# Message buckets of 256 rows in place of 248, read back over all 128 lanes

**Profiler page.** How to read it: one execution, slowest core, us unless ns; L and a number is a source line. 1 busy time by engine, 2 the same in 40 slices (tenths; PEclk the granted TensorE clock), 3 DMA queues, 4 the chain that set the end, 5 groups by cost and what they waited for, 6 DMA issues and landing times. The chain is left out here.

```text
span 3850.0 us, 72981 instructions
## 1 busy us (share of the span) xinstructions
PE 2335.2 (61%) x25909; PEld 2006.4 (52%) x25909; DVE 2371.0 (62%) x5223; ACT 1353.5 (35%) x2720; POOL 2015.9 (52%) x1792
## 2 busy tenths in 40 slices
PE   6924778777777778777777777777323332333330
PEld 5823566666666666666666666666322222233330
DVE  9964777877777777777777778778312222222224
ACT  7942444444444444444444444445200000000000
POOL 7247877777777777777777777774000000000002
PEclk8656888888888888888888888888666666666665
DMA  8042344444444444444444444444122222222220
GB/s 282 14 123 57 104 119 129 116 120 118 118 118 120 116 119 126 113 119 121 118 118 118 119 118 118 118 118 122 65 104 108 108 108 108 108 108 108 108 96 12
DMA packets 159013, 429.11 MB, mean 111 GB/s; under 512 B 83484, under 2 KB 83484, under 8 KB 139100
## 3 DMA queue, kind: packets, MB, share of 16 engines
q0 software_dynamic: 67888, 194.98, 18.2%
q1 hardware_dynamic: 87716, 223.07, 16.8%
q10 hardware_dynamic: 3004, 5.90, 0.4%
HBM read 287.85 MB, written 135.96 MB: 110 GB/s over the span
## 5 line engine op out<-in xcount | busy, mean ns | idle before, releaser
L652 POOL DMA_INDIRECT slot<-table,gidx x1616 | 1780.4, 1102 | 611.1 <-issue 601.1
L751 PE MATMUL route<-parts,oh_r 128*128 128x148 bf16 x11312 | 836.8, 236 | 3.2 <-DVE parts L1093 3.0
L751 PEld LDWEIGHTS route<-parts,oh_r 128*128 128x128 bf16 x11312 | 790.1, 102 | 83.0 <-issue 60.1
L1411 PE MATMUL acc<-rows,onehot 124*128 124x147 bf16 x2856 | 297.6, 290 | 729.4 <-issue 652.5
L1395 DVE TENSOR_TENSOR onehot<-count,mine 124x7168 bf16<-124x7168 bf16 x51 | 198.5, 3892 | 787.6 <-ACT mine L1376 787.6
L1411 PEld LDWEIGHTS acc<-rows,onehot 124*128 124x128 bf16 x2856 | 291.5, 157 | 735.5 <-issue 735.5
L981 DVE TENSOR_SCALAR oh_r<-iota_r,spot 128x896 bf16<-128x896 f16 x1616 | 613.1, 449 | 60.6 <-PE route L751 60.5
L804 ACT ACTIVATE routed<-route 128x444 bf16<-128x444 f32 (+1 forms) x1010 | 507.8, 513 | 272.7 <-PE route L751 253.7
L1487 POOL TENSOR_TENSOR x_bet<-base,bet 128x2448 f32<-128x2448 f32 x1 | 5.3, 5334 | 1025.7 <-POOLq L1353 1025.7
L767 PE MATMUL pwin<-slot,oh_d 128*128 128x144 bf16 x1616 | 173.8, 282 | 446.1 <-DMA slot<-table,gidx 414.5
L767 PEld LDWEIGHTS pwin<-slot,oh_d 128*128 128x128 bf16 x1616 | 152.2, 156 | 471.2 <-issue 390.8
(11 more groups left out here) (218 smaller groups left out, 3040.2 us busy)
## 6 DMA issues: line engine op xcount, KB each, us to landing
rows<-perm SPq DMA_DIRECT2D x51, 2007.2 KB
oh_t<-dst_row SPq DMA_DIRECT2D x101, 512.0 KB
attr<-in_edge_attr SPq DMA_DIRECT2D x101, 320.0 KB
slot<-table,gidx POOLq DMA_INDIRECT x1616
perm<-zeros SPq DMA_DIRECT2D x53, 388.5 KB
table<-tab SPq DMA_DIRECT2D x3, 676.0 KB, 5.5
weight_t<-weights SPq DMA_DIRECT2D x101, 8.0 KB
perm<-routed,sidx POOLq DMA_INDIRECT x101, 5.4
```

The source lines that it names most:

```text
L652: e.indirect_dma_start(out=slot[:, s, g, :], out_offset=None, in_=table0, in_offset=bass.IndirectOffsetOnAxis(ap=gidx[:, s, g:g + 1], axis ...
L751: mm = e.matmul(route[:, (NPH * m + phase) % 2, RC * (j - a):RC * (j - a + 1)], oh_r[:, c, slot_of, :], parts[:, s % 2, c, :], start=(c == ...
L1411: mm = e.matmul(acc[:, b % 2, 0:3 * MW], onehot[0:TP, b % 2, :, c], rows[0:TP, b % RS, c, 0:3 * MW], start=(c == 0), stop=(c == COLS - 1))
```

**Old kernel.**

- median of 3 runs: 3856.54 us (3850.14 to 3861.76)
- the profiled execution's own time: 3851.91 us
- its span in the trace: 3850.0 us
- loads of the buckets in the last large part: 51, of 2007.2 KB each, issued from 2749.9 to 3699.5 us
- window 3000 to 3100 us: DMA busy share, rate: 0.25, 108 GB/s
- the same window: busy PE / DVE / ACT: 29.09 / 23.83 / 2.89 us of 100
- the same window: granted TensorE clock: 0.64
- window 0 to 120 us: loads and zero fill (53 stores of 388.5 KB): 230 GB/s on average

**Task.**

```python
# layer 1: x = layernorm(x + sum over edges of x[row] * deg^-0.5[row] * deg^-0.5[col])
gate = silu(edge_attr @ W1.T + b1) @ W2.T + b2
gate = gate + sum(emb[z[src]] * (emb[z[dst]] @ adaptW.T), -1)
cw = where(distances < 6, 0.5 * (cos(pi * distances / 6) + 1), 0)
mj = node_mult[dst]
msg = gate * h[dst] * (cw * mj)[:, None]
agg = segment_sum(msg, src, N)      # src is in random order here
tot = segment_sum(mj, src, N)
x = layernorm(h + agg / clip(tot, 1e-8)[:, None])   # then * gamma + beta
```

**Change tried.** A bucket holds 256 rows. The zero fill covers the last 64 rows of a bucket, and two more runs of 64 rows in the first and the last bucket. The DRAM tensor is declared by slots, and `perm` is a view of it by rows. At the end each of the 128 lanes gets 56 slots in a row (16,576 bytes, as much as a lane had before), where 124 lanes got two rows each. `COLS` stays 56 (256 * 28 / 128). The tests on the number of rows of a bucket follow the new constants.

```diff
--- before.py
+++ after.py
@@ -40,10 +40,10 @@
 MW = C + 1
 RC = 3 * MW + 1
 ROW = R * RC
-CAP = 248
-CLEAR = 200
-CLEAR_EDGE = 152
-TP = CAP // 2
+CAP = 256
+CLEAR = 192
+CLEAR_EDGE = 128
+COLS = CAP * R // P
 ROW_SHARE = float(-(-65536 // S))
 SPARE = NB * CAP
 PERM = SPARE + NT * P
@@ -118,7 +118,8 @@
     weights = nc.dram_tensor("weights", (P, K), F32).ap()
     queries = nc.dram_tensor("queries", (P, NP2 * EM), F32).ap()
     far_rows = nc.dram_tensor("far_rows", (NODE_ROWS, TW), F32).ap()
-    perm = nc.dram_tensor("perm", (PERM, ROW), BF16).ap()
+    slots = nc.dram_tensor("slots", (PERM * R, RC), BF16).ap()
+    perm = slots.rearrange("(r j) c -> r (j c)", j=R)
 
     ctx = ExitStack()
     with ctx:
@@ -261,8 +262,8 @@
                     e.wait_ge(blank, 1)
                     e.dma_start(table0[NODE_ROWS:NODE_ROWS + P, :], zeros[:, 0:2 * EX].bitcast(F32)).then_inc(filled, 16)
                     for first in cleared:
-                        e.dma_start(perm[first:first + CAP - CLEAR, :].rearrange("a c -> (a c)").rearrange(
-                            "(p c) -> p c", p=P), zeros[:, :]).then_inc(filled, 16)
+                        e.dma_start(slots[R * first:R * (first + CAP - CLEAR), :].rearrange("(p a) c -> p (a c)", p=P),
+                                    zeros[:, :]).then_inc(filled, 16)
                     e.wait_ge(types_got, 16 * NP2)
                     e.dma_start(queries.rearrange("p (h c) -> p h c", c=EM), tab[:, :, 0:EM]).then_inc(stored, 16)
                     for k, (a, b) in enumerate(PARTS):
@@ -1339,7 +1340,6 @@
 
         with ExitStack() as ph:
             RS = 3
-            COLS = 2 * R
             rows = sb("rows", [P, RS, COLS, RC], BF16, ph)
             mine = sb("mine", [P, 2, COLS], BF16, ph)
             count = sb("count", [P, P, COLS], BF16, ph)
@@ -1357,8 +1357,8 @@
                         for b in range(NB):
                             if b >= RS:
                                 e.wait_ge(used, b - RS + 1)
-                            e.dma_start(rows[0:TP, b % RS].rearrange("p a c -> p (a c)"),
-                                        perm[CAP * b:CAP * (b + 1), :].rearrange("(p a) c -> p (a c)", p=TP)
+                            e.dma_start(rows[:, b % RS].rearrange("p a c -> p (a c)"),
+                                        slots[R * CAP * b:R * CAP * (b + 1), :].rearrange("(p a) c -> p (a c)", p=P)
                                         ).then_inc(rows_in[b % RS], 16)
 
                 @block.scalar
@@ -1373,7 +1373,7 @@
                             e.wait_ge(rows_in[b % RS], 16 * (b // RS + 1))
                             if b >= 2:
                                 e.wait_ge(ohs, b - 1)
-                            e.activation(mine[0:TP, b % 2], rows[0:TP, b % RS, :, RC - 1], ACT.Copy
+                            e.activation(mine[:, b % 2], rows[:, b % RS, :, RC - 1], ACT.Copy
                                          ).then_inc(keyed, 1)
                             if b:
                                 put(b - 1)
@@ -1392,7 +1392,7 @@
                             e.wait_ge(keyed, b + 1)
                             if b >= 2:
                                 e.wait_ge(used, b - 1)
-                            e.tensor_tensor(onehot[0:TP, b % 2], count[0:TP], bc_mid(mine[0:TP, b % 2], P),
+                            e.tensor_tensor(onehot[:, b % 2], count[:, :, :], bc_mid(mine[:, b % 2], P),
                                             ALU.is_equal).then_inc(ohs, 1)
                             if b >= 2:
                                 add(b - 2)
@@ -1408,8 +1408,8 @@
                             if b >= 2:
                                 e.wait_ge(summed, b - 1)
                             for c in range(COLS):
-                                mm = e.matmul(acc[:, b % 2, 0:3 * MW], onehot[0:TP, b % 2, :, c],
-                                              rows[0:TP, b % RS, c, 0:3 * MW], start=(c == 0), stop=(c == COLS - 1))
+                                mm = e.matmul(acc[:, b % 2, 0:3 * MW], onehot[:, b % 2, :, c],
+                                              rows[:, b % RS, c, 0:3 * MW], start=(c == 0), stop=(c == COLS - 1))
                             mm.then_inc(used, 1)
 
         def center(e, done, val, mean, centred):
```

**Estimate beforehand.** ScalarE's wait for bucket loads, carried by four of 16 DMA engines, was taken as the bound. 51 times (19.06 - 6.2) saves 656 us, less 0 to 3 us for zero fill: 3203 us, range 3160 to 3290 us.

**Effect.** New time over old: 0.8228, so faster.

The changed kernel takes 3177.9 us (median of 8 runs, 3164.82 to 3180.05), against 3859.15 us for the kernel before (8 runs, 3850.14 to 3868.24). The ratio is 0.8228, with a 95% interval of 0.8211 to 0.8245: 681 us less, where 653 us less were predicted. The profiled execution took 3181.47 us, its span is 3179.4 us (3851.91 and 3850.0 us before).

The account below looks back on a forecast made before the run.

Parts of the forecast that it names:

- Reading the spare capacity: Last large part: 108 GB/s at share 0.25 means four full engines of 16; 124 lanes go to four, 128 to all 16.
- The pace of 6.2 us a bucket: Last large part: each of 51 buckets expected at 6.2 us in place of 19.06 us, 656 us saved.
- the turn of a buffer: Last large part: 9.5 us key to last matmul plus about 8 us issue and transfer, three buffers: 5.9 us a bucket.
- The transfer of 5.1 to 6.3 us a bucket: Last large part: loading a bucket's 2.12 MB at 336 to 414 GB/s should take 5.1 to 6.3 us, not 19.06.
- The sum: Whole kernel: 51 times (19.06 - 6.2) is 656 us saved, against 0 to 3 us for zero fill; 3203 us predicted.
- the last part: The last large part, where the 51 buckets are read back; ScalarE stood idle 971.9 us there for loads.
- Its 56 matmuls: Last large part: TensorE's matmuls for one bucket, taken as 5.15 us or a little more.
- The larger zero fill: Beside the counting, to about 290 us: 7 MB more, some 19 us of DMA, priced at 0 to 3 us.
- the middle part: The part of the kernel ahead of the last large part; it was said to keep its work.
- The rival: Last large part: 128 lanes also go to four engines, 19.7 us a bucket, kernel 3888 us; chance of slower 0.03.

**Why the prediction was right.**

**The cause.** The old load of a bucket went over 124 SBUF lanes, and such a transfer was carried by only 4 of the 16 DMA engines. The load over 128 lanes is carried by all 16. Nothing else in the change makes the gain: with the buckets of 256 rows kept, and only their load cut into 124 and 4 lanes, the kernel took 3886.3 us at a DMA share of 0.25 and 108 GB/s, slower than the kernel before (3844.3 us beside it). That was not the price of two transfers a bucket: cut by columns into two, with all 128 lanes in each, the load cost nothing (3174.0 us). With the buckets of 248 rows kept, and their load cut into 112 and 12 lanes, it took 3324.7 us, ratio 0.8642, against 0.8228 for the whole change. So about three quarters of the gain come with the busy engines alone. The rest needs all 128 lanes in one transfer: with 112 and 12 lanes the engines were taken at 0.98 and moved 223 GB/s, where the changed kernel moved 338 GB/s at 0.86.

**Reading the spare capacity: right.** The prediction took a rate of 108 GB/s at a share of 0.25 in a stretch where ScalarE waits for nothing but loads as four full engines out of 16, and the run with 124 and 4 lanes bears it out. The number of engines follows the largest divisor up to 16 of the number of lanes, as far as the runs tell: 124 and 4 lanes gave a share of 0.25, 120 and 8 lanes 0.90 (15 of 16 would be 0.94, and 8 of 16 only 0.5); 112 and 12 lanes gave 0.98. The Trainium skill, DMA: Bandwidth & Descriptors, section Why a DMA increments its semaphore by 16 and not by 1, states that rule: the largest count up to 16 that divides the slowest dimension of both sides; the traces agree.

**The pace of 6.2 us a bucket: right, and for the reason that was given.** From the first to the last key a bucket took 19.28 us before and 6.13 us after. The estimate was the turn of a buffer: 9.5 us from key to last matmul and about 8 us for issue and transfer, over three buffers. That sum gives 5.8 us, not the 5.9 us that was written, and it was set up to 6.2 us with no reason given. The measured landing took 9.7 us in the median, 1.7 us more than the estimate. Three buffers turned in 3 * 6.13 = 18.4 us, which leaves 8.7 us from key to last matmul, 0.8 us less. The two misses offset each other in part, and the closeness of 6.2 is partly luck. That the turn and not the transfers set the pace is shown by the fourth buffer: with it the gaps in the DMA strip closed, a bucket took 5.04 us, and the kernel 3109.2 us. At 5.04 us the 2.12 MB of a bucket flow at 421 GB/s with every engine taken, so there the transfers are the limit.

**The transfer of 5.1 to 6.3 us a bucket: the measured one lies just below it.** It came from rates of 336 to 414 GB/s in the first 120 us, most of them those of stores of zeros. Two slices that are as busy show 331 and 300 GB/s, so the slow end was read too high. The loads themselves reached 425 GB/s once the buffers no longer held them up.

**The sum: 28 us too small.** 653 us less were predicted (656 us less in the last part, 3 us more for the zero fill) and 681 us less measured. In the two traces the last part became 683 us shorter, 27 us more than the product of 51 buckets and 12.86 us. The term that was mis-sized is the beginning of the old last part: its first buckets were priced like any other. Up to the third key the kernel before took 79.0 us (33.1, 26.1 and 19.8 us for a bucket), where three times 19.06 us are 57.2 us, so there were 22 us more to save; the changed kernel took 18.2 us for the three, as priced. The four engines moved only 69 GB/s up to the first key, at the same share of 0.25 at which they later moved 108 GB/s; what held them back is open. The other 5 us are small misses over the 48 buckets behind (19.12 in place of 19.06 us before, 6.17 in place of 6.2 us after). Against this the last part began 12.1 us later in the profiled execution. The remaining 11 us of the 681 lie between the profiled executions and the medians, which the traces do not explain.

**TensorE: a small miss with no weight.** Its 56 matmuls were taken as 5.15 us or a little more. They became shorter than those of the kernel before: their busy time fell from 297.6 to 226.8 us for 51 buckets, as TensorE stood idle less and the granted clock in windows of the last part rose from 0.64 to 0.87. With four buffers it was 1.00, the upper level of 2.4 GHz, and a bucket's matmuls took 3.88 us.

**The larger zero fill and the middle part: open.** The fill was priced at 0 to 3 us, and it ends at about 102 us, far from anything that waits. The profiled execution reached its last part 12.1 us later than before. Most of that built up in the loop over the tiles (its last gather started at 2657.3 in place of 2646.8 us, its first at 242.2 in place of 240.7 us). The five other kernels with 256 rows got to their last part at 2760.3, 2763.0, 2766.6, 2763.3 and 2741.1 us, the two with 248 rows at 2749.9 and 2741.7 us. The lateness goes with the 1,616 gathers on GpSimd: they took 1780.4 and 1774.9 us in the two kernels with 248 rows, 1788.0 us in the changed kernel, 1787.6 to 1793.6 us in the four late ones of the five, and 1772.1 us in the early one. One of the 256-row executions is as early as the earliest, so these do not settle whether the layout costs some 12 us or nothing; whichever it is, it is under a fiftieth of the gain.

**The rival was the right one to name.** That 128 lanes are dealt to four engines as well was priced at 3888 us; made true with 124 and 4 lanes it measured 3886.3 us. That the two agree within 2 us is partly luck: the price was 31 us above the kernel before, and the run was 42 us above the kernel before beside it. Its condition did not hold for a transfer over 128 lanes.

**What to carry to other kernels.**

Where an engine waits for a load while the mean DMA share stands still at a plain fraction such as 0.25, look at the number of lanes of the transfer before its size: here 124 lanes gave 108 GB/s where 128 lanes gave 338 GB/s, and 425 GB/s with a fourth buffer, and padding each bucket by 8 rows, 3.2% more bytes, took 17.7% off the kernel. Lay the data out so that one transfer spans all 128 lanes; cutting 124 lanes into 112 and 12 got the engines busy, and still only half of the rate. When the transfers are fast, count the turn of a buffer anew: three buffers left no gap in the transfers at 19 us a bucket, and at 6 us a fourth one was worth another 56 us in the last part (5.04 us a bucket).

**What the runs showed of the hardware that was not expected.**

A full DMA share does not mean a full rate. Over lanes 0 to 63 and then 64 to 127 of a bucket, the 16 engines were taken at 1.01 and moved 214 GB/s; over all 128 lanes (four buffers) they were taken at 1.00 and moved 425 GB/s, and cutting by columns lost nothing (3174.0 us against 3177.9 us). So a packet is counted as busy while it moves at half of the rate, and what sets the rate is which lanes are in flight together. That the limit is the way into a part of the lanes is argued and not shown apart, since with the lanes the places in DRAM change that are read at one time. The Trainium skill, SBUF — State Buffer, section Door 1: The DMA port swizzle, says that lanes 0 to 63 reach only 8 of 16 ports, with about 218 GB/s at best against 436 GB/s for all lanes; the run with two halves agrees, with 214 against 425 GB/s.

The cuts into 112 and 12 lanes (223 GB/s at a share of 0.98) and into 120 and 8 lanes (193 GB/s at 0.90) lose about half of the rate too, and in the kernel before, the four engines moved only 69 GB/s up to the first key, at the same share as the 108 GB/s after it. The two cuts were expected at 3165 to 3215 us, if only the number of engines counted, and took 3324.7 and 3427.8 us. That there, too, engines meet on the way to the same lanes would fit the run with two halves, but no run shows which packets met, and it stays an argument.

The one core that ran drew 425 GB/s from DRAM over 100 us, with four buffers.
